# Modulation of two adaLN layers moved into the prelude of the softcap attention

**Trace summary.** How to read it: one execution, slowest core, us unless ns; L and a number is a source line. 1 busy time by engine, 2 the same in 40 slices (tenths; PEclk the granted TensorE clock), 3 DMA queues, 4 the chain that set the end, 5 groups by cost and what they waited for, 6 DMA issues and landing times. The chain is left out here.

```text
span 1898.1 us, 29858 instructions
## 1 busy us (share of the span) xinstructions
PE 1507.7 (79%) x10326; PEld 861.9 (45%) x10334; DVE 1385.2 (73%) x3050; ACT 1381.5 (73%) x1242; POOL 261.1 (14%) x358
## 2 busy tenths in 40 slices
PE   5548889789798798797896756469999888999973
PEld 4313333343243333333432313358888745566643
DVE  1754848868869778688688415577777779999994
ACT  0059999999999999999999995244354555766730
POOL 0102313212223122132132111000000000000000
PEclk9879999999999899999899998689999898999986
DMA  3400000000000000000000200200000000001000
GB/s 113 155 1 1 1 1 7 2 8 1 2 7 1 2 7 1 2 7 1 8 1 1 73 1 1 67 7 7 11 6 0 1 1 23 23 22 34 33 22 23
DMA packets 34157, 32.40 MB, mean 17 GB/s; under 512 B 2996, under 2 KB 33248, under 8 KB 34016
## 3 DMA queue, kind: packets, MB, share of 16 engines
q1 hardware_dynamic: 34016, 30.54, 5.3%
HBM read 22.05 MB, written 8.49 MB: 16 GB/s over the span
## 5 line engine op out<-in xcount | busy, mean ns | idle before, releaser
L420 ACT ACTIVATE a_TP<-SC 128x2048 f32<-128x2048 f32 x288 | 560.6, 1947 | 129.1 <-PE SC L532 129.0
L426 ACT ACTIVATE a_TP<-a_TP 128x2048 f32<-128x2048 f32 x288 | 572.0, 1988 | 0.0
L554 PE MATMUL OB<-a_TP,a_VA 128*17 128x512 f32 (+3 forms) x3072 | 321.4, 508 | 10.2 <-issue 7.8
L532 PE MATMUL SC<-a_QT,a_KT 64*128 64x512 f16 (+3 forms) x1536 | 182.3, 338 | 159.8 <-ACT a_TP L420 158.0
L395 POOL TENSOR_SCALAR_AFFINE_SELECT a_TP<-a_TP 128x512 f32<-128x512 f32 x256 | 180.2, 722 | 718.5 <-ACT a_TP L426 718.5
L532 PEld LDWEIGHTS SC<-a_QT,a_KT 64*128 64x128 f16 x1536 | 53.2, 96 | 378.5 <-ACT a_TP L420 341.7
L477 PE MATMUL AUX<-a_WQKV,a_HT 128*128 128x512 f32 x256 | 125.2, 615 | 10.9 <-DVE a_VR L720 7.7
L554 PEld LDWEIGHTS OB<-a_TP,a_VA 128*17 128x17 f32 x3072 | 62.5, 97 | 138.9 <-issue 111.5
L809 DVE COPY a_OS<-OB 128x512 f32<-128x512 f32 x64 | 43.9, 686 | 61.3 <-PE OB L554 61.1
L726 DVE COPY a_KT<-AUX 128x1024 f16<-128x1024 f16 x64 | 44.2, 690 | 56.5 <-PE AUX L492 55.7
L492 PE MATMUL AUX<-ident,STAGE 128*128 128x128 f16 x1024 | 70.8, 224 | 12.9 <-DVE a_VR L720 12.8
(11 more groups left out here) (361 smaller groups left out, 2918.2 us busy)
## 6 DMA issues: line engine op xcount, KB each, us to landing
X<-in_L_attn_x_dram SPq DMA_DIRECT2D x8, 1024.0 KB, 5.6
out_dram<-STAGE SPq DMA_DIRECT2D x4, 1024.0 KB, 4.4
out_dram<-t_EKV SPq DMA_DIRECT2D x4, 1024.0 KB, 4.4
wmod<-in_L_wmod_dram SPq DMA_DIRECT2D x2, 1536.0 KB, 7.9
r_ROWS<-mod_dram SPq DMA_DIRECT2D x8, 256.0 KB, 4.8
STAGE<-in_L_ffn_W_dram SPq DMA_DIRECT2D x2, 640.0 KB
r_GR<-mod_dram SPq DMA_DIRECT2D x8, 128.0 KB, 4.7
a_VR<-mod_dram SPq DMA_DIRECT2D x7, 128.0 KB, 2.8
```

The costliest lines, as they stand in the source:

```text
L420: nc.scalar.activation(TP[:, u % NTP], SC[:], ACT.Tanh, scale=1.0 / (50.0 * DK ** 0.5 * SPLIT_SCALE ** 2)).then_inc(s_th, 1)
L426: nc.scalar.activation(t, t, ACT.Exp, scale=50.0).then_inc(s_ex, 1)
L532: last = nc.tensor.matmul(SC[:, j, at:at + n], KT[rows, pair, i * P:(i + 1) * P], QT[rows, pair, n0:n0 + n], start=True, stop=True)
L554: last = nc.tensor.matmul(OB[m % 2][32 * j:32 * j + DK + 1, to:to + n], VA[:, i, 4 * q + j, :], TP[:, u % NTP, j, at:at + n], start=(i == ...
```

**Old kernel.**

- Median of 3 runs (lowest to highest): 1895.75 us (1895.52 to 1897.68)
- Time of the profiled execution: 1899.79 us
- Span of its trace: 1898.1 us
- Mean granted TensorE clock: 0.929
- Busy: TensorE matmul, VectorE, ScalarE, GpSimd: 79%, 73%, 73%, 14%
- ScalarE, tanh of the units (x288): 560.6 us busy, 129.1 us idle before it
- ScalarE, exp of the units (x288): 572.0 us busy, no idle before it
- Granted clock, 0 to 38, 38 to 55, 55 to 75, 75 to 110, 110 to 160 us: 1.00, 1.00, 0.96, 0.70, 0.85

**Computes.**

```python
mod = (_silu(L0_c) @ L0_wmod).reshape(8, 6, 1, -1)      # c: 8x256, wmod: 256x1536
sa, ca, ga, sb, cb, gb = (mod[:, i] for i in range(6))
ga = (2 * (ga >= 0) - 1) * jnp.maximum(jnp.abs(ga), 0.25)   # gb in the same way
h = _layernorm(x) * (1 + ca) + sa
x = x + ga * attention(h)       # 16 heads of 16; q, k = rms_norm; softmax(tanh(s / 50) * 50), causal
h = _layernorm(x) * (1 + cb) + sb
x = x + gb * routed_block(h)    # top 128 of 1024 rows: attention and a gated MLP
mod = (_silu(L1_c) @ L1_wmod).reshape(8, 6, 1, -1)      # and the same again with
...                                                     # time mixing and top-2 experts
```

**Patch.**

`modulation` becomes a class `Modulation` whose steps are called from the attention's block. Its buffers lie in `TP`, its PSUM in the two banks `OB`. Layer 0's product and columns are worked out ahead of the first `hT`; layer 1's product comes after `qkv` 4 on TensorE and its columns after the first `norm_qk` group on VectorE. Scale, shift and gate are worked out per layer. The x of batch 0 is loaded ahead of the projection weights. The copies of the transposed weights come between the statistics of the first layer norm and its scaling. The clearing of `OB` moves to the end of the prelude, and tanh 0 and 3 of batch 0 get waits on the modulation's use of `TP`.

```diff
-def modulation(nc, sem, g, cs, wmods):
...
+class Modulation:
+    def __init__(self, nc, sem, g, room, banks):
...
+    def load_weights(self, sp, wmods, l):
+        sp.dma_start(self.wmod[:, l, :, :], wmods[l].rearrange("(h p) n -> p h n", p=P)).then_inc(self.s_wm[l], 16)
+    def store(self, sp, mod_dram):
+        sp.wait_ge(self.s_rows, 1)
+        for l in range(2):
+            sp.dma_start(mod_dram[l].rearrange("v b c -> (v b) c"), self.rows[:, l, :]).then_inc(self.s_st, 16)
+        sp.wait_ge(self.s_st, 32)
...
+    def columns(self, dve, l):
+        nc, gate = self.nc, self.gate
+        link = Linker(dve, self.s_chain, l, 4)
+        dve.wait_ge(self.s_mm, l + 1)
+        link(nc.vector.tensor_copy(self.MOD[:, l], self.ps_m[:, l]))
+        v = self.MOD[:, l].rearrange("p (a b h) n -> p a b h n", a=2, b=3)
+        for a in range(2):
+            nc.vector.tensor_scalar(gate[:, 0, l, a], v[:, a, 2], 0.0, 2.0, ALU.is_ge, ALU.mult)
+            last = nc.vector.scalar_tensor_tensor(out=gate[:, 1, l, a], in0=v[:, a, 2], scalar=-1.0, in1=v[:, a, 2],
+                                                  op0=ALU.mult, op1=ALU.max)
+        link(last)
+        link(nc.vector.tensor_scalar(gate[:, 1, l], gate[:, 1, l], 0.25, None, ALU.max))
+        for a in range(2):
+            nc.vector.tensor_scalar(v[:, a, 1], v[:, a, 1], 1.0, None, ALU.add)
+            last = nc.vector.scalar_tensor_tensor(out=v[:, a, 2], in0=gate[:, 0, l, a], scalar=-1.0,
+                                                  in1=gate[:, 1, l, a], op0=ALU.add, op1=ALU.mult)
+        link(last)
+        link.done()
+        nc.vector.tensor_copy(gate[:, 0, l], gate[:, 1, l]).then_inc(self.s_done, 1)
+    def rows_out(self, dve):
+        dve.wait_ge(self.s_rt, 1)
+        self.nc.vector.tensor_copy(self.rows, self.ps_r).then_inc(self.s_rows, 1)
...
+    def product(self, pe, l):
+        pe.wait_ge(self.s_cte, 1)
+        pe.wait_ge(self.s_wm[l], 16)
+        for m in range(12):
+            for h in range(2):
+                last = self.nc.tensor.matmul(self.ps_m[:, l, m, :], self.wmod[:, l, h, m * P:(m + 1) * P], self.cT[:, l, h, :],
+                                             start=(h == 0), stop=(h == 1))
+        last.then_inc(self.s_mm, 1)
+    def rows_t(self, pe):
+        pe.wait_ge(self.s_done, 2)
+        for l in range(2):
+            last = self.nc.tensor.transpose(self.ps_r[:, l, :], self.MOD[:, l].rearrange("p v b -> p (v b)"), self.ident[:])
+        last.then_inc(self.s_rt, 1)
...
+        mod = Modulation(nc, sem, g, TP[:].rearrange("p n j c -> p (n j c)"), OB)
...
             def _(sp):
+                xv = x.rearrange("b (i p) c -> p (b i) c", p=P)
+                mod.load_c(sp, cs)
+                mod.load_weights(sp, wmods, 0)
+                sp.dma_start(X[:, 0:NT, :], xv[:, 0:NT, :]).then_inc(s_x, 16)
                 for m, w in enumerate((w_q, w_k, w_v)):
                     sp.dma_start(WN[:, m], w.rearrange("(h p) c -> p h c", p=P)).then_inc(s_w, 16)
                 sp.dma_start(WO[:], w_o.rearrange("(h p) c -> p h c", p=P)).then_inc(s_wo_ld, 16)
-                xv = x.rearrange("b (i p) c -> p (b i) c", p=P)
-                sp.dma_start(X[:, 0:NT, :], xv[:, 0:NT, :]).then_inc(s_x, 16)
+                mod.load_weights(sp, wmods, 1)
                 with sp.Fori(1, B) as b:
                     sp.wait_ge(s_x, 16 * b)
                     sp.dma_start(X[:, bass.ds(b * NT, NT), :], xv[:, bass.ds(b * NT, NT), :]).then_inc(s_x, 16)
+                mod.store(sp, g["mod_dram"])
...
                     if not (isinstance(b, int) and NU * b + u < NTP):
                         act.wait_ge(s_pv, NU * b + u - NTP + 1)
+                    elif u == 0:
+
+                        act.wait_ge(mod.s_mm, 2)
+                    elif u == NTP - 1:
+                        act.wait_ge(mod.s_st, 32)
...
             def _(pe):
+                mod.c_t(pe)
+                mod.product(pe, 0)
                 pe.wait_ge(s_w, 48)
...
+                pe.wait_ge(mod.s_id, 3)
                 for e in NEXTS:
+                    if e == ("qkT_half0", 0):
+                        mod.rows_t(pe)
                     extra(*e, 0)
+                    if e == ("qkv", 4):
+                        mod.product(pe, 1)
                 scores(0, 0)
...
             def _(dve):
-                for m in range(3):
-                    dve.wait_ge(s_wt, m + 1)
...
-                nc.vector.memset(OB[0][:, :], 0.0)
-                nc.vector.memset(OB[1][:, :], 0.0).then_inc(s_zero, 1)
+                mod.silu(dve)
...
                 ln = ln_link(0)
-                for step in range(8):
+                for step in range(4):
+                    layer_norm(0, step, ln)
+                mod.columns(dve, 0)
+                for m in range(3):
+                    dve.wait_ge(s_wt, m + 1)
+                    nc.vector.tensor_copy(WQKV[:, :, m * D:(m + 1) * D],
+                                          AUX[m % 2][:, :].rearrange("p (h o) -> p h o", h=2)).then_inc(s_wte, 1)
+                dve.wait_ge(s_wo_ld, 16)
+                dve.wait_ge(s_wt, 3)
+                for step in range(4, 8):
                     layer_norm(0, step, ln)
                 for e in NEXTS:
                     extra(*e, 0)
...
                             norm_qk(0, e[1] // 6, step, norm)
+                        if e[1] == 4:
+                            mod.columns(dve, 1)
+                mod.rows_out(dve)
+                nc.vector.memset(OB[0][:, :], 0.0)
+                dve.wait_ge(mod.s_rows, 1)
+                nc.vector.memset(OB[1][:, :], 0.0).then_inc(s_zero, 1)
                 units(0, True, False)
...
-            modulation(nc, sem, g, [a["L0_c"], a["L1_c"]], [a["L0_wmod"], a["L1_wmod"]])
```

More of the change, by code:

```diff
@@ L76, in done @@
         assert self.k == self.steps, (self.k, self.steps)
-def modulation(nc, sem, g, cs, wmods):
[L82 to L95, removed]
-            ("identity", "tanh", "silu", "c_transposed", "cT", "product"))
[L97 to L175, removed]
@@ L178, in softcap_attention, with take, load_c, identity @@
-def softcap_attention(nc, sem, g, x, w_q, w_k, w_v, w_o, w_router, next_loads):
+class Modulation:
+    def __init__(self, nc, sem, g, room, banks):
+        self.nc, self.MOD, self.ident, self.ident16 = nc, g["MOD"], g["ident"], g["ident16"]
+        at = 0
+        def take(*shape):
+            nonlocal at
+            n = 1
+            for k in shape[1:]:
+                n *= k
+            at += n
+            return room[0:shape[0], at - n:at]
+        self.wmod = take(P, 2, 2, 6 * D).rearrange("p (l h n) -> p l h n", l=2, h=2)
+        self.c_nat, self.c_tanh, self.c_silu = (take(B, 2, D).rearrange("p (l c) -> p l c", l=2) for _ in range(3))
+        self.cT = take(P, 2, 2, B).rearrange("p (l h b) -> p l h b", l=2, h=2)
+        self.gate = take(P, 2, 2, 2, 2, B).rearrange("p (k l a h b) -> p k l a h b", k=2, l=2, a=2, h=2)
+        self.rows = take(12 * B, 2, P).rearrange("p (l c) -> p l c", l=2)
+        self.ps_c = banks[0][:, 0:4 * B].rearrange("p (l h b) -> p l h b", l=2, h=2)
+        self.ps_m = banks[0][:, P:P + 24 * B].rearrange("p (l m b) -> p l m b", l=2, m=12)
+        self.ps_r = banks[1][0:12 * B, 0:2 * P].rearrange("p (l c) -> p l c", l=2)
+        self.s_ld, self.s_wm, self.s_chain = sem("mod_c_loaded"), [sem("mod_w_loaded0"), sem("mod_w_loaded1")], sem("mod_dve_chain")
+        self.s_rt, self.s_rows, self.s_st, self.s_done = (sem("mod_" + n) for n in ("rows_transposed", "rows", "stored", "done"))
+        self.s_id, self.s_th, self.s_silu, self.s_ct, self.s_cte, self.s_mm = (sem("mod_" + n) for n in
+            ("identity", "tanh", "silu", "c_transposed", "cT", "product"))
+    def load_c(self, sp, cs):
+        for l in range(2):
+            sp.dma_start(self.c_nat[:, l, :], cs[l]).then_inc(self.s_ld, 16)
+    def load_weights(self, sp, wmods, l):
[5 more added lines that the diff above has]
+        sp.wait_ge(self.s_st, 32)
+    def identity(self, pool):
+        nc, ident = self.nc, self.ident
+        nc.gpsimd.memset(ident[:], 0.0).then_inc(self.s_id, 1)
+        pool.wait_ge(self.s_id, 1)
+        nc.gpsimd.affine_select(out=ident[:], in_=ident[:], compare_op=ALU.not_equal, fill=1.0, base=0,
+                                pattern=[[-1, P]], channel_multiplier=1).then_inc(self.s_id, 1)
+    def tanh(self, act):
+        act.wait_ge(self.s_ld, 32)
+        self.nc.scalar.activation(self.c_tanh, self.c_nat, ACT.Tanh, scale=0.5).then_inc(self.s_th, 1)
+    def silu(self, dve):
+        nc = self.nc
+        dve.wait_ge(self.s_th, 1)
+        nc.vector.scalar_tensor_tensor(out=self.c_silu, in0=self.c_tanh, scalar=1.0, in1=self.c_nat,
+                                       op0=ALU.add, op1=ALU.mult).then_inc(self.s_silu, 1)
+        dve.wait_ge(self.s_silu, 1)
+        nc.vector.tensor_scalar(self.c_silu, self.c_silu, 0.5, None, ALU.mult).then_inc(self.s_silu, 1)
+        dve.wait_ge(self.s_id, 2)
```

(37 more changed lines are left out.)

**Forecast.** ScalarE, nearly always busy, sets the pace from the first tanh, so time saved before it comes off the end: 31.7 us at Z less 1.5 for layer 1's columns gives 30.2, hence 1865.5 us, range 1860.5 to 1870.

**Outcome.** New time over old: 0.9843, so faster.

The changed kernel takes 1868.16 us (median of 4 runs, 1864.71 to 1873.06) against 1896.05 us beside it: 27.9 us less, a ratio of 0.9843 (95% interval 0.9817 to 0.9868). Run again at the end of the experiments it took 1868.94 us against 1898.13, 0.9832 (0.9801 to 0.9862).

The account below looks back on a forecast made before the run.

Parts of the forecast that it names:

- the first scaling of Z starts at 22.4 us: In the prelude: with loads and statistics under layer 0's product, Z starts near 22.4 us, 31.7 us sooner than 54.10.
- layer 1's product costs nothing and its columns 1.5 us: Layer 1's 10.3 us product fits TensorE's 12.7 us wait for the first norm; its columns on VectorE give back 1.5 us.
- The step that failed: From Z to first tanh: only the columns' 1.5 us come off Z's 31.7, so the tanh starts 30.2 us sooner, near 86.
- The way to the other side: In the units: shifted against TensorE's clock, ScalarE's 129 us of waits grow by 32, giving 1898 us; slower overall had chance 0.01.
- the modulation's row copy and store fall behind the first scores and hold up no later tanh: Row transposes, strip clearing (1.0 us) and store fall behind first scores or under second norm; waits met before tanh 0 and 3.

**Why the prediction was right, and where its sum was short.**

**Main cause of the outcome.** The gain of 27.9 us is the prelude ahead of the attention's first tanh: it starts at 88.21 us instead of 116.35, 28.14 us sooner, and again at 88.42 in a second trace. Everything behind it is as long as it was: from the first tanh to the start of the last exp 1043.1 us before and 1045.2 after, and from there to the end 738.7 and 737.9. Work was hardly removed; it stopped standing in a row. Two overlaps carry most of it. Layer 1's modulation product now sits on TensorE in the time in which VectorE normalizes the first group of q and k: put back behind layer 0's product alone, the first tanh came at 98.65 us and the kernel took 1880.09 us. And the loads of x and of the weights, with the statistics of the layer norm, run under layer 0's product: held until that product was done, the first tanh came at 99.58 us and the kernel took 1881.84 us. These two are worth 10.25 and 11.34 us at the first scaling of Z, the normalized x, which moved by 31.66 us in all. The rest is not put back alone by any run, but the rows give it: layer 0's product waits for its own weights only and starts 3.86 us sooner, and the loads no longer wait for the columns, the transposes of the modulation's rows and the store, which took 6.08 us before (32.43 to 38.51 us); with the two overlaps that makes 31.53 us. With products, columns, store and loads all put back in a row, but without a block of their own, the first tanh came at 115.14 us and the ratio to the kernel before was 0.9993 (0.9981 to 1.0006). The block's end is worth about 0.4 us: from the store's issue to the next load 2.44 us pass with it and 2.02 without.

**The forecast that the first scaling of Z starts at 22.4 us: right.** It started at 22.44, 31.66 us sooner than before. Layer 0's product ran from 7.95 to 18.3 us, x was there at 10.79, the statistics ended under the product, and columns and transposes of the weights ran side by side.

**The forecast that layer 1's product costs nothing and its columns 1.5 us: right, with a wrong size.** The columns took 1.49 us on VectorE's path. The product took 5.42 us in its new place, not the 10.3 taken from the kernel before, because TensorE was at its upper clock level there. With product and columns left out, the first tanh came only 0.58 us sooner: the 1.50 us of the columns were there, but the projections behind the norm took 6.67 us instead of 6.01 and 0.92 of them were lost again by the first tanh. That the product helped the clock is not shown: without any product in that place, the kernel before took 5.36 us for those projections behind the same wait of 12.71 us.

**The step that failed: everything between Z and the first tanh was carried over at its old durations, but for those columns.** That gave 30.2 us for the head, the time up to the first tanh; it measured 28.14. The missing 2.0 us are TensorE's clock: the first copy of q and k came 10.26 us behind the start of Z instead of 8.48 (1.78 us), the rest of the first group lost 0.27 more, the second group 0.65, and the transposes of q and k gave 0.67 back. The last two follow the time at which the level rises: from 2 to 4 us behind the start of the second group's projections the granted clock is 0.50 instead of 0.66, and from 2 to 4 us behind the start of the transposes 0.77 instead of 0.50. That they nearly cancel is luck. With thirteen filler matmuls ahead of the product, the record of the clock shows 0.50, the lower of the two levels (1.2 of 2.4 GHz), beside a first qkv just as slow, 10.27 us behind Z; with the old order restored it was 8.47. The Trainium skill, "TensorE: Matmul & The Clock Gate", Part 1: The HAM clock gate, says that the gate has two states and that the throttled one is the default; the trace agrees, with 10.38 us and later 5.42 us for the same 48 records. What held the level down up to 33 us in the changed kernel, while in the old order it was already up when the first qkv began, is not settled. It is no accident of one trace: in all six traces with the new order, with loads held or layer 1's product moved or left out too, the first copy came 10.10 to 10.27 us behind Z.

**The way to the other side, that the units shift against the clock and ScalarE's waits for scores grow by 32 us: did not come.** From first tanh to last exp the two kernels differ by 2 us, and the eight traces spread from 1040.7 to 1046.6 us. Its price was also misread: the 32 us were a quarter of the 129.1 us that ScalarE stands idle before the tanh, but 113.02 of these are the wait for the first tanh, which is the head itself. Only 16.1 us of such waits lie behind it, and 17.5 in the changed kernel (102.3 less 84.80).

**The forecast that the modulation's row copy and store fall behind the first scores and hold up no later tanh: right.** Row copy and store were issued at 88.27 and 88.71 us, behind the first tanh, and the fourth tanh, which has the wait for the store, followed the exp ahead of it without idle time (97.92 us).

The end, 1865.5 us forecast against 1868.16 measured, was short by 2.7 us: 2.0 from the head, and the remaining 0.7 within the spread of the executions.

**What to carry to other kernels.**

A setup block that ends with a store and is followed by loads is a row of waits, and its parts are placed one by one: what the first step needs stays ahead, what is needed late goes into a wait that a trace shows on the same engine and that is longer than it (12.7 us here, for 5.4 us of matmuls), and loads are issued in the order of need. The end of the block by itself was worth about 0.4 us; putting the steps in a row again took all of the gain. A sum of idle time is split before it prices a risk: 113.02 of the 129.1 us ahead of the tanh were the very stretch that the change shortens. When a stage is moved, its durations on TensorE may not move with it: the same 48 records took 10.38 and 5.42 us in one trace.

**What the runs showed of the hardware.**

The granted clock of the profile reads 1.00 from the start of a trace until its first recorded change (about 43 us in the changed kernel), whatever the level is: there the first product took 10.38 us and the second, at 37.92 us, 5.42 us, both under 1.00. With thirteen filler matmuls ahead of the product the record begins earlier and shows 0.50 for stretches of the same durations (1.95 us for eight weight transposes in both). The 1.00 of the kernel before from 0 to 38 us says as little: its 96 records of the product took 20.62 us, the slow pace. The Trainium skill, "TensorE: Matmul & The Clock Gate", Part 1, warns that clock events in a trace have been observed to be unreliable and should not be fully trusted; here the durations serve as the check. The level also fell while TensorE was busy: in the run with filler during layer 0's product (1.00 up to 10 us, 0.50 from 11 us), and in the changed kernel at about 43 us, at the end of the 5.42 us of layer 1's product (1.00 up to 43 us, 0.50 from 43.5 us).

ScalarE's recorded durations creep up without the work becoming slower. Kernel after, timeline of ScalarE, 80 to 162 us:

```profile
119.26 1.93 ACT L445 ACTIVATE a_TP<-SC 128x2048 f32<-128x2048 f32 x1
...
122.82 1.94 ACT L445 ACTIVATE a_TP<-SC 128x2048 f32<-128x2048 f32 x1
...
126.77 1.88 ACT L445 ACTIVATE a_TP<-SC 128x2048 f32<-128x2048 f32 x1 [0.21 <-PE SC L560]
```

Between waits the starts lie 3.56 us apart, while the duration grows from 1.88 us until a wait of 0.21 us sets it back; in the kernel before the longest tanh reads 2.25 us, in the changed one 2.13. So the busy times of tanh, 560.6 us before and 555.2 after on the two pages, are no gain of 5 us.

The time of one and the same kernel spread by up to 10.6 us within four runs (1860.38 to 1870.99), while its first tanh came at 88.21 and 88.42 us in the two executions that were traced (1873.06 and 1869.02 us): a change of the head is better judged by where the first unit starts than by one time.
